# A graph layer's second pass: head sums earlier on VectorE, an exponential read from PSUM, stacked copies on ScalarE

## The chip, the cores and the metric

The kernel runs on one core of a Trainium2 chip. The time is device microseconds of one execution; three runs are given by their median. TensorE is PE, VectorE is DVE, ScalarE is ACT, GpSimd is POOL, and SyncE is SP, whose queue issues the DMAs spoken of here. Each engine works through its own instructions in order and waits on semaphores for the others.

## The reference, cut to what matters

One layer works on 10,000 rows of 1024 numbers. A normalized copy of x feeds a graph convolution and a linear attention with 16 heads of 64; their sum with x is x2. Then:

```python
# attention, per head: phi_q, k_sum and kv come from the first pass
z = jnp.einsum('bhsd,bhd->bhs', phi_q, k_sum)
ctx = jnp.einsum('bhsd,bhde->bhse', phi_q, kv) / (z[..., None] + EPS)
...
# feed-forward on the normalized x2: two gates of silu(a) * b, 32 wide
shared = _swiglu(flat @ w_in.T) @ w_out.T
g_probs = jax.nn.softmax(flat @ wg.T + gb, axis=-1)      # 2 groups
e_logits = flat @ we.T + eb                              # 8 experts, 4 a group
... the two best experts of the best group get weights w_se ...
h = _swiglu(flat @ w1.T)
for e in range(NUM_EXPERTS):
    routed = routed + h * w_se[:, e:e + 1] @ w2[e].T
return (shared + routed).reshape(Bs, Ts, C)
```

The output is x2 plus this feed-forward.

## The kernel before, in words

The rows are cut into 79 tiles of 128. A first pass over the tiles makes the graph product, keys and queries; a middle part adds the edges; the second pass, with which the change deals, makes the rest. Both passes are software pipelines: `step2(t)` on each engine handles several tiles at different stages, and steps 6 to 73 are a loop on the device with four steps written out in its body.

In step t the second pass holds tile m = t+2 (z and the scaled phi), t (`mix`: the attention's product, in two halves of 512 columns), p = t-1 (second layer norm, `xn2`, split into an upper and a lower half in 16 bits), o = t-2 (`gate_in`, `gate_out`: the feed-forward's gates from `fin`) and r = t-3 (`ffn`: the feed-forward's last products, and the output).

- DVE in step t: `mixed(p, 1)` (L1282 adds the attention's half to x2, L1285 takes statistics), the layer norm's statistics (up to L1349), `gate_in` (L1292 to L1300: logits, expert scores and the silu's exponent into one tile `exb`), the lower half of `xn2` (L1354, waits for ACT's upper half L729), `mixed(t, 0)`, the z chain for tile m (L1362 sums each head's 64 columns, L1365 scales, L1367 takes the reciprocal), the lower half of the turned gates (L1370), `gate_out` (L1311 to L1334: sigmoids, ranks of the experts, weights, and `sh3`, three stacked pieces of the shared gate), the lower half of the scaled phi (L1377) and the output's sum (L1382, twice).
- ACT in step t: `xn2` (L725), its upper half (L729), the exponential over all of `exb` (L732), copies of the turned gates (L736, L738), 16 scalings of phi's heads by 1/z (L744) and the upper half of the result (L748).
- POOL in step t: the product of phi with the summed keys (L600) for tile t+2, then the layer norm's power (L603, L605).
- PE in step t: first half of mix, transposes of the gates (L953, L955), second half of mix, ffn, fin. The products are three each, of upper and lower halves (L841 to L843).
- SP in step t: the transposing DMA of phi's halves for tile t+1 (L481), the load of phi for tile t+3 (L462), the loads of x2 (L468), the transposing DMA of `xn2` (L497), the store of the output for tile t-3 (L503). The store waits for the last L1382, so the queue comes to the next step's L481 only after it.

The chained instructions of `gate_in` and `gate_out` each wait for the one before by the semaphore `gate_chain` (the helper `do`).

Of the kernel before, what the change touches and what calls it, by code (L numbers as in the profile page):

```python
# [65 lines left out]
def gps_layer(nc, x, src, dst, gnn_W, gnn_b, Wq, Wk, Wv, Wo, w_in, w_out, w1, w2, wg, we, gb, eb, out):  # L66
# [31 lines left out]
    with ExitStack() as ctx:  # L98
# [3 lines left out]
        def sem(name):  # L102
            return ctx.enter_context(nc.semaphore(name))
# [216 lines left out]
        gate_chain = sem("gate_chain")  # L320
        gate_exp = sem("gate_exp")
        h_turned, h_hi, h_lo = sem("h_turned"), sem("h_hi"), sem("h_lo")
        ffn_done = sem("ffn_done")
# [48 lines left out]
        E_INDEX = 2 * ET + 4  # L372
        GATE_EXP, GATE_READ, GATE_N = 9, 13, 27

# [236 lines left out]
        def _(act):  # L611
# [107 lines left out]
            def step2(t):  # L719
                now, post, last = t.within(NT), (t - 1).within(NT), (t - 3).within(NT)  # L720
                p, o, r, m = t - 1, t - 2, t - 3, t + 2
                if post:
                    act.wait_ge(rstd2_ready, count_of(p, 2, 2))
                    wait(act, n_lo, count_of(o, 1, 1))
                    act.activation(xn2[:, :], xp[p.slot(R2)], ACT.Identity, bias=mv2[:, 0:1], scale=mv2[:, 1:2])\  # L725
                       .then_inc(xn2_ready, 1)
                    act.wait_ge(xn2_ready, count_of(p, 1, 1))
                    wait(act, n_turned, count_of(o, 16, 16))
                    act.activation(ns[:, 0, :], xn2[:, :], ACT.Copy).then_inc(n_hi, 1)  # L729
                if o.within(NT):  # L730
                    act.wait_ge(gate_chain, count_of(o, GATE_N, GATE_EXP))
                    act.activation(exb[:, :], exb[:, :], ACT.Exp).then_inc(gate_exp, 1)  # L732
                if last:
                    act.wait_ge(h_turned, count_of(r, 1, 1))
                    wait(act, ffn_done, count_of(t - 4, 2, 2))
                    act.activation(hwT_hi[:, :, :].rearrange("p c n -> p (c n)"), ps[:, 1, 0:2 * P], ACT.Copy)\  # L736
                       .then_inc(h_hi, 1)
                    act.activation(sh3T[:, :], ps[0:3 * HID, 1, 2 * P:3 * P], ACT.Copy).then_inc(h_hi, 1)  # L738
                if m.within(NT):
                    f = phi[m.slot(2)]  # L740
                    act.wait_ge(z_chain, count_of(m, 3, 3))
                    for k in range(H):
                        head = f[:, k * DH:(k + 1) * DH]
                        o_ = act.activation(head, head, ACT.Copy, scale=z16[:, k:k + 1])  # L744
                    o_.then_inc(a_ready, 1)
                    act.wait_ge(a_ready, count_of(m, 1, 1))
                    wait(act, a_turned, count_of(m - 1, 16, 16))
                    act.activation(as_[:, 0, :], f, ACT.Copy).then_inc(a_hi, 1)  # L748

            walk2(act, step2, pair)  # L750


        @block.tensor
        def _(pe):
# [190 lines left out]
            def step2(t):  # L945
# [4 lines left out]
                if last:  # L950
                    pe.wait_ge(gate_chain, count_of(r, GATE_N, GATE_N))
                    for g in range(NGRP):
                        pe.transpose(ps[:, 1, g * P:(g + 1) * P],  # L953
                                     hw[:, g * EPG:(g + 1) * EPG, :].rearrange("p e h -> p (e h)"), ident[:, :])
                    pe.matmul(ps[0:3 * HID, 1, 2 * P:3 * P], sh3[:, :].bitcast(F32), ident[:, :],  # L955
                              start=True, stop=True).then_inc(h_turned, 1)
# [13 lines left out]
                if post:  # L970
                    pe.wait_ge(n_turned, count_of(p, 16, 16))
                    if o.within(NT):
                        pe.wait_ge(gate_chain, count_of(o, GATE_N, GATE_READ))
                    for c in range(C):
# [8 lines left out]
        def _(dve):  # L983
# [303 lines left out]
            def gate_in(p):  # L1287
# [6 lines left out]
                do(dve.tensor_scalar(gs[:, 1:2], gs[:, 0:1], 0.0, None, ALU.is_gt))  # L1294
                do(dve.scalar_tensor_tensor(exb[:, 0:1], gs[:, 0:1], -1.0, gs[:, 0:1], ALU.mult, ALU.min))
                do(dve.scalar_tensor_tensor(v8[:, :], pen_a[:, :], gs[:, 1:2], pen_b[:, :], ALU.mult, ALU.add))
                do(dve.tensor_tensor(v8[:, :], v8[:, :], lg[:, NGRP:], ALU.add))
                do(dve.tensor_reduce(gs[:, 2:3], v8[:, :], AX_X, ALU.max))
                do(dve.tensor_scalar(exb[:, 1 + NSIL:], v8[:, :], gs[:, 2:3], None, ALU.subtract))
                do(dve.tensor_scalar(exb[:, 1:1 + NSIL].rearrange("p (k h) -> p k h", k=2),  # L1300
                                     f[:, 0:4 * HID].rearrange("p (k h) -> p k h", k=2)[:, :, 0:HID],
                                     f_ninv, 80.0, ALU.mult, ALU.min))

            def gate_out(p):
# [4 lines left out]
                pe8 = exb[:, 1 + NSIL:]  # L1309
                dve.wait_ge(gate_exp, count_of(p, 1, 1))  # L1310
                do(dve.tensor_scalar(rec[:, :], exb[:, 0:1 + NSIL], 1.0, None, ALU.add))  # L1311
                do(dve.reciprocal(rec[:, :], rec[:, :]))
                do(dve.scalar_tensor_tensor(hs2, ab[:, :, 0:HID], f_inv,
                                            rec[:, 1:].rearrange("p (k h) -> p k h", k=2), ALU.mult, ALU.mult))
                do(dve.scalar_tensor_tensor(hs2, ab[:, :, HID:2 * HID], f_inv, hs2, ALU.mult, ALU.mult))
# [10 lines left out]
                do(dve.reciprocal(gs[:, 4:5], gs[:, 3:4]))  # L1326
                do(dve.tensor_tensor(gs[:, 5:6], gs[:, 4:5], rec[:, 0:1], ALU.mult))
                do(dve.tensor_scalar(rank[:, :], rank[:, :], gs[:, 5:6], None, ALU.mult))
                wait(dve, h_turned, count_of(p - 1, 1, 1))
                do(dve.tensor_tensor(hw[:, :, :], hs[:, None, HID:].to_broadcast([P, NEXP, HID]),  # L1330
                                     rank[:, :, None].to_broadcast([P, NEXP, HID]), ALU.mult))
                do(dve.tensor_copy(sh3[:, 0:HID], hs[:, 0:HID]))
                do(dve.tensor_tensor(sh3[:, HID:2 * HID], hs[:, 0:HID], sh3[:, 0:HID].bitcast(F32), ALU.subtract))
                do(dve.tensor_copy(sh3[:, 2 * HID:], hs[:, 0:HID]))  # L1334

            def step2(t):
# [13 lines left out]
                if gate:  # L1350
                    gate_in(o)
                if post:
                    dve.wait_ge(n_hi, count_of(p, 1, 1))
                    dve.tensor_tensor(ns[:, 1, :], xn2[:, :], ns[:, 0, :], ALU.subtract).then_inc(n_lo, 1)  # L1354
                if now:
                    mixed(t, 0)
                if ahead:
# [51 lines left out]
```

## Time and profile before

| | before |
|---|---|
| median of 3 runs | 2961.84 us (2961.56 to 2962.69) |
| profiled execution, own time | 2969.85 us |
| span of the profiled execution | 2968.1 us |
| PE busy | 88% of the span |
| DVE busy | 68% |
| ACT busy | 49% |
| POOL busy | 14% |

The shares run over both passes and the middle. The second pass takes the span from about 1540 us on. In a timeline row the first number is the start in us from the span's start, the second how long the instruction took; the bracket at the end says how long the engine stood idle ahead of it and what released it. An instruction that is issued and then held by something other than a semaphore shows as a long one, not as idle time. PE's rows overlap, as its products are pipelined.

### The profile page before, as it was taken

What the parts mean: (1) busy time and instruction counts of PE and PEld (TensorE: products, weight loads), DVE (VectorE), ACT (ScalarE), POOL (GpSimd) and SP (SyncE); (2) the same over time, 40 slices, a digit from 0 to 9 for tenths busy, and PEclk for the clock granted to TensorE, in tenths of its full rate; (3) what the DMA queues carried; (4) which work ended last, traced back from release to release, by engine and by line L of the source; (5) the groups of instructions that cost most, each with busy time, mean ns of one, the idle gap of its engine ahead of it and who ended that gap; (6) DMA issues with size and microseconds to landing.
All of it is one profiled execution on the core that took longest, in us unless ns stands there. A gap on an engine that the chain in (4) does not pass through costs nothing.

```text
span 2968.1 us, 52522 instructions
## 1 busy us (share of the span) xinstructions
PE 2623.7 (88%) x16414; PEld 1556.3 (52%) x16414; DVE 2010.3 (68%) x4750; ACT 1463.7 (49%) x2927; POOL 413.3 (14%) x536
## 2 busy tenths in 40 slices
PE   5799999999999999986379888888888888889897
PEld 4455555655555655552135555555555555555554
DVE  6585555555555555553148888888888888888887
ACT  1466666666666666652134444444444444444442
POOL 2000000000000000006531111111111111111110
PEclk9799999999999999998689999999999999999999
DMA  4365555555555555547666555555555555555553
GB/s 133 104 206 165 170 170 170 177 173 167 169 168 171 177 174 166 169 146 152 124 135 142 142 142 142 142 142 142 142 142 142 142 142 142 142 142 142 142 144 86
DMA packets 621397, 447.29 MB, mean 151 GB/s; under 512 B 520666, under 2 KB 520666, under 8 KB 621140
## 3 DMA queue, kind: packets, MB, share of 16 engines
q1 hardware_dynamic: 612088, 424.07, 52.1%
q0 software_dynamic: 8640, 20.98, 3.8%
q10 hardware_dynamic: 540, 0.98, 0.1%
q14 instruction: 103, 0.84, 0.1%
q8 instruction: 26, 0.43, 0.1%
HBM read 146.38 MB, written 175.31 MB: 108 GB/s over the span
## 4 chain that ended last, share of the span: by engine, by line
issue 42%; DVE 18%; DMA 17%; POOL 8%; SPq 7%; PE 4%; ACT 3%; DVEq 0%; POOLq 0%; ACTq 0%
DMA xreg<-in_x_dram 12%; POOL pa L600 6%; SPq L443 4%; DMA x_mixed_rows<-pa,e_idx 4%; DVE xreg L1160 3%; DVE xs L1139 3%; SPq L448 2%; DVE stats L1119 2%; DVE hb L1152 2%; POOL mv L603 1%; DVE phq L1134 1%; ACT pa L744 1%; DMA pa<-xs 1%; PE ps L841 1%; PE ps L842 1%
## 5 line engine op out<-in xcount | busy, mean ns | idle before, releaser
L841 PE MATMUL ps<-w_hi,pa 128*128 128x512 f16 x2528 | 960.3, 380 | 9.8 <-DMA pa<-xs 9.8
L842 PE MATMUL ps<-w_lo,pa 128*128 128x512 f16 x2528 | 960.1, 380 | 0.0
L843 PE MATMUL ps<-w_hi,pa 128*128 128x512 f16 x2528 | 959.7, 380 | 0.0
L744 ACT ACTIVATE pa<-pa,z 128x64 f32<-128x64 f32 x1264 | 310.7, 334 | 416.1 <-DVE z L1367 416.1
L1119 DVE BATCH_NORM_STATS2 stats<-xreg 128x6 f32<-128x512 f32 x158 | 101.6, 685 | 468.4 <-DMA xreg<-in_x_dram 468.3
L843 PEld LDWEIGHTS ps<-w_hi,pa 128*128 128x128 f16 x2528 | 247.9, 98 | 299.6 <-issue 2.5
L841 PEld LDWEIGHTS ps<-w_hi,pa 128*128 128x128 f16 x2528 | 247.7, 98 | 273.2 <-DMA pa<-xs 10.3
L842 PEld LDWEIGHTS ps<-w_lo,pa 128*128 128x128 f16 x2528 | 247.8, 98 | 264.4 <-issue 2.0
L725 ACT ACTIVATE m<-r,mv 128x1024 f32<-128x1024 f32 x79 | 98.0, 1241 | 448.2 <-POOL mv L605 448.2
L667 ACT ACTIVATE pa<-ps,sc 128x512 f32<-128x512 f32 x158 | 107.1, 678 | 395.7 <-PE ps L843 395.7
L841 PE MATMUL ps<-w_hi,hwT_hi 128*128 128x512 f32 x316 | 147.8, 468 | 163.2 <-DVE hwT_lo L1370 120.3
L600 POOL TENSOR_TENSOR pa<-pa,ksb 128x1024 f32<-128x1024 f32 x79 | 186.0, 2354 | 387.0 <-DMA pa<-phi_q_rows 386.9
L543 POOL TENSOR_TENSOR mv_slot<-mv_slot,mhalf 128x1 f32<-128x1 f32 x79 | 42.8, 542 | 1198.7 <-DVE mv_slot L1128 1198.7
L841 PEld LDWEIGHTS ps<-w_hi,hwT_hi 128*128 128x128 f32 x316 | 68.8, 218 | 213.4 <-issue 195.1
L1354 DVE TENSOR_TENSOR m<-m 128x1024 f16<-128x1024 f32 x79 | 96.8, 1225 | 105.6 <-ACT m L729 105.6
L874 PE MATMUL ps<-pa 128*128 128x129 f32 (+1 forms) x1264 | 159.4, 278 | 0.3 <-DVE pa L1134 0.2
L603 POOL TENSOR_TENSOR mv<-mv,mhalf 128x1 f32<-128x1 f32 x79 | 42.8, 542 | 809.7 <-DVE mv L1349 809.7
L1134 DVE SCALAR_TENSOR_TENSOR phq<-ps,sc,phq 128x512 f32<-128x512 f32 x158 | 118.2, 748 | 54.1 <-ACT phq L671 54.0
L874 PEld LDWEIGHTS ps<-pa 128*128 128x128 f32 (+1 forms) x1264 | 147.3, 191 | 1.8 <-DVE pa L1134 1.1
L841 PE MATMUL ps<-wk_hi,pa 128*128 128x128 f16 x632 | 111.6, 221 | 35.0 <-DMA pa<-xs 34.0
L842 PE MATMUL ps<-w_lo,hwT_hi 128*128 128x512 f32 x316 | 140.8, 446 | 0.0
L843 PE MATMUL ps<-w_hi,hwT_lo 128*128 128x512 f32 x316 | 140.2, 444 | 0.0
(240 smaller groups left out, 5012.7 us busy)
## 6 DMA issues: line engine op xcount, KB each, us to landing
xreg<-in_x_dram SPq DMA_DIRECT2D x78, 512.0 KB, 5.0
phi_q_rows<-phq SPq DMA_DIRECT2D x78, 512.0 KB, 3.6
h_rows<-hb SPq DMA_DIRECT2D x78, 512.0 KB, 2.6
x_mixed_rows<-xreg SPq DMA_DIRECT2D x156, 256.0 KB, 2.3
pa<-phi_q_rows SPq DMA_DIRECT2D x78, 512.0 KB, 3.6
xreg<-x_mixed_rows SPq DMA_DIRECT2D x156, 256.0 KB, 4.0
out_dram<-r SPq DMA_DIRECT2D x78, 512.0 KB, 3.0
r<-in_L_gnn_W_dram SPq DMA_DIRECT2D x1, 4096.0 KB, 14.6
```

What stands on the lines that cost most here:

```text
L443: sp.dma_start_transpose(xT[n.slot(R1)].rearrange("p k c n -> p (k c) n"), xs.rearrange("p k n -> p (k n)")).then_inc(x_turned, 16)
L600: pool.tensor_tensor(f, f, ksb[:, :], ALU.mult).then_inc(z_product, 1)
L667: act.activation(o, kq_bank(t, j), ACT.Relu, scale=q_ninv).then_inc(kq_exp, 1)
L725: act.activation(xn2[:, :], xp[p.slot(R2)], ACT.Identity, bias=mv2[:, 0:1], scale=mv2[:, 1:2])\
L744: o_ = act.activation(head, head, ACT.Copy, scale=z16[:, k:k + 1])
L841: pe.matmul(o, l_hi, r_hi, start=start, stop=False)
L842: pe.matmul(o, l_hi, r_lo, start=False, stop=False)
L843: return pe.matmul(o, l_lo, r_hi, start=False, stop=stop)
L874: mm = pe.matmul(bank(4 + c // 3)[:, (c % 3) * (P + 1):(c % 3 + 1) * (P + 1)], phi1[s][0:rows, c * P:(c + 1) * P], xn1[s][0:rows, c, :], s ...
L1119: o = dve.bn_stats(stats[:, h, :], xin[s][:, h * HALF:(h + 1) * HALF])
L1134: dve.scalar_tensor_tensor(o, kq_bank(t, j), s_s, o, ALU.add, ALU.max).then_inc(kq_read, 1)
L1354: dve.tensor_tensor(ns[:, 1, :], xn2[:, :], ns[:, 0, :], ALU.subtract).then_inc(n_lo, 1)
```

## The change

In `gate_in` the last instruction (L1300, the silu's exponent with a clamp at 80) goes; ACT now takes the exponential of the 64 columns straight from PSUM with the scale built in, in one activation, and that of the other nine columns of `exb` in a second; the clamp becomes a minimum with 1e30 in L1311. The z chain stands ahead of L1354. The two copies of `sh3` (L1332, L1334) become one activation at the end of ACT's step, and the difference between them (L1333) stands behind L1377, without the chain. PE waits for both pieces ahead of its transposes, and for the exponentials ahead of fin.

```diff
-        GATE_EXP, GATE_READ, GATE_N = 9, 13, 27
+        GATE_EXP, GATE_HS, GATE_N = 8, 12, 23
...
                 if o.within(NT):
+                    act.wait_ge(fin_done, count_of(o, 1, 1))
                     act.wait_ge(gate_chain, count_of(o, GATE_N, GATE_EXP))
-                    act.activation(exb[:, :], exb[:, :], ACT.Exp).then_inc(gate_exp, 1)
+                    act.activation(exb[:, 0:NSIL].rearrange("p (k h) -> p k h", k=2),
+                                   bank(0)[:, 0:4 * HID].rearrange("p (k h) -> p k h", k=2)[:, :, 0:HID], ACT.Exp,
+                                   scale=f_ninv).then_inc(gate_exp, 1)
+                    act.activation(exb[:, NSIL:], exb[:, NSIL:], ACT.Exp).then_inc(gate_exp, 1)
...
+                if o.within(NT):
+                    act.wait_ge(gate_chain, count_of(o, GATE_N, GATE_HS))
+                    wait(act, h_turned, count_of(r, 1, 1))
+                    act.activation(sh3[:, :].rearrange("p (k h) -> p k h", k=3)[:, 0:3:2, :],
+                                   hs[:, None, 0:HID].to_broadcast([P, 2, HID]), ACT.Copy).then_inc(sh_hi, 1)
...
                     pe.wait_ge(gate_chain, count_of(r, GATE_N, GATE_N))
+                    pe.wait_ge(sh_hi, count_of(r, 1, 1))
+                    pe.wait_ge(sh_lo, count_of(r, 1, 1))
...
-                        pe.wait_ge(gate_chain, count_of(o, GATE_N, GATE_READ))
+                        pe.wait_ge(gate_chain, count_of(o, GATE_N, GATE_HS))
+                        pe.wait_ge(gate_exp, count_of(o, 2, 2))
...
-                do(dve.tensor_scalar(exb[:, 1:1 + NSIL].rearrange("p (k h) -> p k h", k=2),
-                                     f[:, 0:4 * HID].rearrange("p (k h) -> p k h", k=2)[:, :, 0:HID],
-                                     f_ninv, 80.0, ALU.mult, ALU.min))
...
-                dve.wait_ge(gate_exp, count_of(p, 1, 1))
-                do(dve.tensor_scalar(rec[:, :], exb[:, 0:1 + NSIL], 1.0, None, ALU.add))
+                dve.wait_ge(gate_exp, count_of(p, 2, 2))
+                do(dve.tensor_scalar(rec[:, :], exb[:, 0:1 + NSIL], BIG, 1.0, ALU.min, ALU.add))
...
-                do(dve.tensor_copy(sh3[:, 0:HID], hs[:, 0:HID]))
-                do(dve.tensor_tensor(sh3[:, HID:2 * HID], hs[:, 0:HID], sh3[:, 0:HID].bitcast(F32), ALU.subtract))
-                do(dve.tensor_copy(sh3[:, 2 * HID:], hs[:, 0:HID]))
...
-                if post:
-                    dve.wait_ge(n_hi, count_of(p, 1, 1))
-                    dve.tensor_tensor(ns[:, 1, :], xn2[:, :], ns[:, 0, :], ALU.subtract).then_inc(n_lo, 1)
-                if now:
-                    mixed(t, 0)
                 if ahead:
                     f = phi[m.slot(2)]
...
                     dve.reciprocal(z16[:, :], z16[:, :]).then_inc(z_chain, 1)
+                if post:
+                    dve.wait_ge(n_hi, count_of(p, 1, 1))
+                    dve.tensor_tensor(ns[:, 1, :], xn2[:, :], ns[:, 0, :], ALU.subtract).then_inc(n_lo, 1)
+                if now:
+                    mixed(t, 0)
...
+                if gate:
+                    dve.wait_ge(sh_hi, count_of(o, 1, 1))
+                    dve.tensor_tensor(sh3[:, HID:2 * HID], hs[:, 0:HID], sh3[:, 0:HID].bitcast(F32), ALU.subtract)\
+                       .then_inc(sh_lo, 1)
```

On DVE, between `gate_in` and the first instruction of `gate_out`, before. `exb` holds what is to be exponentiated, `z` the head sums, `m` the halves of `xn2`, `rec` the sigmoids' denominators:

```order
L1299 TENSOR_SCALAR exb<-v,gs 128x8
L1300 TENSOR_SCALAR exb<-ps,sc 128x64
L1354 TENSOR_TENSOR m<-m 128x1024
L1282 SCALAR_TENSOR_TENSOR r<-ps,sc,xreg 128x512
L1285 BN_STATS stats<-r 128x6
L1362 TENSOR_REDUCE z<-pa 128x16
L1365 TENSOR_SCALAR z<-z,sc 128x16
L1367 RECIPROCAL z<-z 128x16
L1370 TENSOR_TENSOR hwT_lo<-ps,hwT_hi 128x256
L1311 TENSOR_SCALAR rec<-exb 128x65
```

The same place of the changed kernel, whose line numbers are about 10 higher here:

```order
L1312 TENSOR_SCALAR exb<-v,gs 128x8
L1364 TENSOR_REDUCE z<-pa 128x16
L1367 TENSOR_SCALAR z<-z,sc 128x16
L1369 RECIPROCAL z<-z 128x16
L1372 TENSOR_TENSOR m<-m 128x1024
L1295 SCALAR_TENSOR_TENSOR r<-ps,sc,xreg 128x512
L1298 BN_STATS stats<-r 128x6
L1377 TENSOR_TENSOR hwT_lo<-ps,hwT_hi 128x256
L1321 TENSOR_SCALAR rec<-exb 128x65
```

The three rows of z moved ahead of the lower half of `xn2`, and the exponent's row is gone.

On ACT, one step before, from the exponential on (`sh` is `sh3`, `pa` holds phi):

```order
L732 ACTIVATE exb<-exb 128x73
L736 ACTIVATE hwT_hi<-ps 128x256
L738 ACTIVATE sh3T<-ps 96x128
L744 ACTIVATE pa<-pa,z 128x64 x16
L748 ACTIVATE xs<-pa 128x1024
```

And in the changed kernel:

```order
L734 ACTIVATE exb<-ps,sc 128x64
L737 ACTIVATE exb<-exb 128x9
L741 ACTIVATE hwT_hi<-ps 128x256
L743 ACTIVATE sh3T<-ps 96x128
L749 ACTIVATE pa<-pa,z 128x64 x16
L753 ACTIVATE xs<-pa 128x1024
L757 ACTIVATE sh<-hs 128x2x32
```

One more exponential stands ahead of the copies of the turned gates, and a copy stands last.

On DVE, the end of the step, before (`hw` and `sh` are the weighted gates that PE transposes next, `r` the output):

```order
L1330 TENSOR_TENSOR hw<-hs,rank 128x256
L1332 CAST sh<-hs 128x32
L1333 TENSOR_TENSOR sh<-hs,sh 128x32
L1334 CAST sh<-hs 128x32
L1377 TENSOR_TENSOR xs<-pa,xs 128x1024
L1382 TENSOR_TENSOR r<-ps,r 128x512 x2
```

And in the changed kernel:

```order
L1338 TENSOR_SCALAR rank<-rank,gs 128x8
L1340 TENSOR_TENSOR hw<-hs,rank 128x256
L1384 TENSOR_TENSOR xs<-pa,xs 128x1024
L1387 TENSOR_TENSOR sh<-hs,sh 128x32
L1393 TENSOR_TENSOR r<-ps,r 128x512 x2
```

The two casts are gone from DVE, and the difference stands behind the lower half of phi.

## Rows read from the trace of the kernel before

**Rows 1.** Page, part 1: busy us (share of the span) and instructions.

```profile
PE 2623.7 (88%) x16414; PEld 1556.3 (52%) x16414; DVE 2010.3 (68%) x4750; ACT 1463.7 (49%) x2927; POOL 413.3 (14%) x536
```

**Rows 2.** Timeline, DVE, one step: start us, us, line, operation, [idle before <-releaser].

```profile
2303.08 0.74 DVE L1282 SCALAR_TENSOR_TENSOR r<-ps,sc,xreg 128x512 f32<-128x512 f32 x1
...
2307.11 0.28 DVE L1300 TENSOR_SCALAR exb<-ps,sc 128x64 f32<-128x64 f32 x1
...
2308.54 1.23 DVE L1354 TENSOR_TENSOR m<-m 128x1024 f16<-128x1024 f32 x1 [1.15 <-ACT m L729]
...
2311.07 1.20 DVE L1362 TENSOR_REDUCE z<-pa 128x16 f32<-128x1024 f32 x1
2312.31 1.11 DVE L1365 TENSOR_SCALAR z<-z,sc 128x16 f32<-128x16 f32 x1
2313.45 0.25 DVE L1367 RECIPROCAL z<-z 128x16 f32<-128x16 f32 x1
2313.63 0.36 DVE L1370 TENSOR_TENSOR hwT_lo<-ps,hwT_hi 128x256 fp32r<-128x256 f32 x1
2313.90 0.18 DVE L1311 TENSOR_SCALAR rec<-exb 128x65 f32<-128x65 f32 x1
...
2318.17 0.18 DVE L1332 CAST sh<-hs 128x32 fp32r<-128x32 f32 x1
...
2318.94 1.23 DVE L1377 TENSOR_TENSOR xs<-pa,xs 128x1024 f16<-128x1024 f32 x1
2320.09 1.28 DVE L1382 TENSOR_TENSOR r<-ps,r 128x512 f32<-128x512 f32 x2
2321.28 0.74 DVE L1282 SCALAR_TENSOR_TENSOR r<-ps,sc,xreg 128x512 f32<-128x512 f32 x1
```

**Rows 3.** Timeline, DVE and POOL, another step.

```profile
2210.73 0.74 DVE L1282 SCALAR_TENSOR_TENSOR r<-ps,sc,xreg 128x512 f32<-128x512 f32 x1
...
2214.47 0.28 DVE L1300 TENSOR_SCALAR exb<-ps,sc 128x64 f32<-128x64 f32 x1
...
2219.20 2.34 POOL L600 TENSOR_TENSOR pa<-pa,ksb 128x1024 f32<-128x1024 f32 x1 [5.55 <-DMA pa<-phi_q_rows]
...
2219.90 1.67 DVE L1365 TENSOR_SCALAR z<-z,sc 128x16 f32<-128x16 f32 x1
```

**Rows 4.** Timeline, DVE, the step without a product on POOL.

```profile
2890.69 0.74 DVE L1282 SCALAR_TENSOR_TENSOR r<-ps,sc,xreg 128x512 f32<-128x512 f32 x1
...
2899.83 0.23 DVE L1365 TENSOR_SCALAR z<-z,sc 128x16 f32<-128x16 f32 x1
...
2907.85 0.74 DVE L1282 SCALAR_TENSOR_TENSOR r<-ps,sc,xreg 128x512 f32<-128x512 f32 x1
```

**Rows 5.** Groups by line, 1700 to 2900 us: busy us, mean ns | idle before.

```profile
L1365 DVE TENSOR_SCALAR z<-z,sc 128x16 f32<-128x16 f32 x66 | 78.0, 1181 | 2.3
```

**Rows 6.** Timeline, SP's DMA queue and POOL, the step of rows 2.

```profile
2303.39 0.36 SPq L503 DMA_DIRECT2D out_dram<-r  x1
2304.05 3.04 SPq L481 DMA_TRANSPOSE pa<-xs  x1
2307.41 0.33 SPq L462 DMA_DIRECT2D pa<-phi_q_rows  x1
...
2311.05 2.34 POOL L600 TENSOR_TENSOR pa<-pa,ksb 128x1024 f32<-128x1024 f32 x1 [5.05 <-DMA pa<-phi_q_rows]
```

**Rows 7.** Timeline, ACT, the step of rows 2.

```profile
2308.34 0.25 ACT L732 ACTIVATE exb<-exb 128x73 f32<-128x73 f32 x1
...
2313.74 3.93 ACT L744 ACTIVATE pa<-pa,z 128x64 f32<-128x64 f32 x16 [4.72 <-DVE z L1367]
```

**Rows 8.** Timeline, PE: mix starts, ffn after idle, the next mix.

```profile
2320.59 0.38 PE L841 MATMUL ps<-w_hi,pa 128*128 128x512 f16 x1
...
2332.09 0.47 PE L841 MATMUL ps<-w_hi,hwT_hi 128*128 128x512 f32 x1 [0.54 <-issue]
...
2336.86 0.38 PE L841 MATMUL ps<-w_hi,pa 128*128 128x512 f16 x1
```

More of the change, by code:

```diff
@@ L321, in gps_layer @@
         gate_exp = sem("gate_exp")
+        sh_hi, sh_lo = sem("sh_hi"), sem("sh_lo")
         h_turned, h_hi, h_lo = sem("h_turned"), sem("h_hi"), sem("h_lo")
@@ L1294, in gate_in @@
                 do(dve.tensor_scalar(gs[:, 1:2], gs[:, 0:1], 0.0, None, ALU.is_gt))
-                do(dve.scalar_tensor_tensor(exb[:, 0:1], gs[:, 0:1], -1.0, gs[:, 0:1], ALU.mult, ALU.min))
+                do(dve.scalar_tensor_tensor(exb[:, NSIL:1 + NSIL], gs[:, 0:1], -1.0, gs[:, 0:1], ALU.mult, ALU.min))
                 do(dve.scalar_tensor_tensor(v8[:, :], pen_a[:, :], gs[:, 1:2], pen_b[:, :], ALU.mult, ALU.add))
@@ L1309, in gate_out @@
                 pe8 = exb[:, 1 + NSIL:]
-                dve.wait_ge(gate_exp, count_of(p, 1, 1))
-                do(dve.tensor_scalar(rec[:, :], exb[:, 0:1 + NSIL], 1.0, None, ALU.add))
+                dve.wait_ge(gate_exp, count_of(p, 2, 2))
+                do(dve.tensor_scalar(rec[:, :], exb[:, 0:1 + NSIL], BIG, 1.0, ALU.min, ALU.add))
                 do(dve.reciprocal(rec[:, :], rec[:, :]))
                 do(dve.scalar_tensor_tensor(hs2, ab[:, :, 0:HID], f_inv,
-                                            rec[:, 1:].rearrange("p (k h) -> p k h", k=2), ALU.mult, ALU.mult))
+                                            rec[:, 0:NSIL].rearrange("p (k h) -> p k h", k=2), ALU.mult, ALU.mult))
                 do(dve.scalar_tensor_tensor(hs2, ab[:, :, HID:2 * HID], f_inv, hs2, ALU.mult, ALU.mult))
@@ L1326, in gate_out @@
                 do(dve.reciprocal(gs[:, 4:5], gs[:, 3:4]))
-                do(dve.tensor_tensor(gs[:, 5:6], gs[:, 4:5], rec[:, 0:1], ALU.mult))
+                do(dve.tensor_tensor(gs[:, 5:6], gs[:, 4:5], rec[:, NSIL:], ALU.mult))
                 do(dve.tensor_scalar(rank[:, :], rank[:, :], gs[:, 5:6], None, ALU.mult))
```

## The prediction

> **What bounds the kernel now.** I read the page's busy shares first, then the groups by line of the second pass, then one step of VectorE (DVE) instruction by instruction, and last SP and GpSimd (POOL) over the same step. By the page PE is busy 88% and DVE 68% of the whole span [rows 1]. That points at PE, but it is an average over two passes. The step of DVE shows another picture. Call S the start of L1282 for the lower half, at 2303.08; the next one is at 2321.28, so this step takes 18.20 us, and in it DVE shows a single wait, 1.15 us ahead of L1354 [rows 2]. Over the 37 steps from 2210.73 [rows 3] to 2890.69 [rows 4] the mean is 679.96/37 = 18.38 us.
>
> DVE is not as busy as it looks. L1365 works on 16 columns and takes 1181 ns on average over 66 instructions [rows 5]; in the one step in which POOL multiplies nothing it takes 0.23 [rows 4]. In the step above it ends at 2312.31 + 1.11 = 2313.42, and POOL's product L600 at 2311.05 + 2.34 = 2313.39 [rows 2, 6]. In another step the ends are 2221.57 and 2221.54 [rows 3]. L1365 cannot run until POOL's product is over; no semaphore does this, so the profile books the wait as busy time.
>
> So the loop that sets the step runs through other engines. The last L1382 lets SP store the output (L503, S+0.31), transpose (L481, S+0.97), and load phi (L462, S+4.33); POOL's product starts when the load has landed, S+7.97, and ends at S+10.31 [rows 6]. Only then does DVE get past L1365, and 7.86 us later the next step begins. The visible wait at L1354 is not on this path: DVE reaches L1365 at S+9.23, 1.08 us before the product ends. The step without a product checks this: 2907.85 - 2890.69 = 17.16 us [rows 4].
>
> **The change, part by part.** All times are relative to S.
>
> The z chain (L1362, L1365, L1367) moves ahead of L1354. It starts where L1300 stood, S+4.03 [rows 2]. L1362 takes 1.24 to the next start, L1365 0.23 [rows 4] since POOL is idle there, with 0.03 to the next, and L1367 0.18 to the next: 1.68 in all. L1354 then starts at S+5.71, against S+5.46 before, when xn2's upper half came from ScalarE (ACT). The 1.15 wait is filled, with 0.25 over. From L1354 the order is as before up to L1285, so 2.53 later (2308.54 to 2311.07) comes L1370, and 0.27 after that L1311, the first instruction of gate_out: S+8.51, against S+10.82 before.
>
> What happens to L1311 decides the sum. It is a one-source instruction with 65 columns from SBUF to SBUF, and it now meets POOL's product, which still runs from S+7.97 to S+10.31 because SP's chain hangs on S alone. No row of before shows the two together. From below, it is not held and ends at S+8.70; from above, it is held like L1365 and ends 0.03 behind the product, at S+10.34. I take the second: L1311 takes 0.18 on 65 columns, just as the copy L1332 does on 32 [rows 2], so it passes its columns twice as fast or more; and it is of L1365's kind, one source and two scalars, SBUF to SBUF.
>
> The Trainium skill (SBUF — State Buffer, "SBUF: two separate sides") says that a VectorE instruction in a two-port mode and a GpSimd instruction shut each other out for a whole instruction. By L1365 the trace agrees, 0.03 us behind the product. VectorE: DVE Perf Modes ("What auto-detection actually checks") wants one source and outermost sizes both even or equal; 65 and 65 are equal, so by that rule L1311 waits and the time is the forecast below; with a lock on L1365 alone it would be the first rival's.
>
> So the lock moves from L1365 to L1311, and the gain is only what no longer stands behind it. Before, from the end of L1365 to the next S: 7.86. Two things leave. From L1365's end (2313.42) to L1311's end (2313.90 + 0.18 = 2314.08) 0.66: L1367, L1370 and L1311's own time now lie ahead of or under the product. From L1332's start to L1377's start 0.77 (2318.17 to 2318.94), of which L1333 comes back behind L1377 with about 0.2. Saved: 0.66 + 0.77 - 0.20 = 1.23. The step is 10.31 + 0.03 + 6.63 = 16.97.
>
> L1300 (0.28) is worth nothing by itself: it lay ahead of the lock. ACT gets one more exponential and one copy of 64 columns, about 0.25 each by L732, which ran at S+5.26 [rows 7]. The two copies of turned head sums behind it go 0.25 later, and L1370 wants them only at S+8.24. The new copy (sh) stands behind the 16 scalings L744, which ran at S+10.66 because z came late [rows 7] and can now start near S+6.3. It needs an instruction of gate_out that lies before L1332's old place, that is before 10.34 + 4.09 = S+14.43, so it is over by S+14.7, and L1333 wants it 1.15 behind L1377's start, at S+15.58. With that cover gone it costs what it is late. L1377's small wait for ACT goes. Of PE's new waits, the one for the exponentials ends near S+5.8, while fin follows the products that wait for L1370; the one for L1333 ends at S+15.8, and a half of mix, 24 products of 512 columns, lies between fin and the transposes that want it. On SP the transposition L497 goes out 0.25 later with n_lo, and what is queued behind it, L503, waits for the step's end anyway. The exponential that now reads PSUM waits for fin_done, for which DVE's L1292 ahead of it has waited already.
>
> Not every step is held. The load lands late in some: in the step from 2210.73 the product starts at 2219.20, S+8.47, while L1300 stood at S+3.74 [rows 3], so L1311 would come at 3.74 + 1.68 + 2.53 + 0.27 = S+8.22, ahead of it, and pass. By this comparison 10 of the 73 steps like it pass. In such a step DVE would need 8.22 + 0.19 + 6.63 = 15.04, less than PE: from one first product of mix to the next PE takes 2336.86 - 2320.59 = 16.27, of which 0.54 is idle, so 15.73 [rows 8]. Held it would take 10.81 + 0.03 + 6.63 = 17.47. A pass is worth 1.7 more.
>
> **Sum.** 74 steps have gate, product and z chain: 74 x 1.23 = 91. Ten passes: 17. The last five steps, with no product, about 3 together (1.4 in the first of them, some 0.4 in the others, whose copies go). 111 us. The profiled execution took 2969.85 with 1.75 outside its span, 0.27% above the median of the runs; I take the 111 from the median: 2961.84 - 111 = 2851.
>
> **Rivals.**
> - L1311 is not held (the lock hits L1365 for another reason). Then DVE needs 15.3 and PE sets the step at 15.73: (18.38 - 15.73) x 74 = 196, with the last steps 200, 2762 us. It is also what one gets by counting every microsecond of waiting that goes. For it: no row shows L1311 held. Against: its speed.
> - Slower. L1362 needs POOL's product. If that product were the one of the same step, L1362 would now wait from S+4.03 to S+10.31 and drag L1354 and all behind it: L1311 would end near 10.31 + 1.68 + 2.53 + 0.27 + 0.19 = S+14.98, the step would take 14.98 + 6.63 = 21.6, and the kernel 74 x 3.4 = 252 us more, 3214. Any step in which the product ends after S+4.03 of its own reader decides it. Against: L1362 starts at 2311.07, when the running product is 0.02 old, and ran without a wait [rows 2, 6], so it reads one that ended a step earlier.
> - No change: the load lands later by what DVE wins. It took 3.64 from issue to product here [rows 6], and in the other step the product began 0.5 later after S [rows 3]; a load of 4.87 in every step would eat the 1.23. Nothing in the change makes it longer, but a shorter step packs the same bytes closer.
>
> **How the numbers follow.** Held as forecast 0.80, L1311 free 0.12, slower 0.04, no change 0.04. The forecast case alone spans no passes (2961.84 - 94 = 2868) to thirty (2961.84 - 145 = 2817), and with 0.15 us a step for L1333's place and ACT's new instructions up to 2880. Since passes depend on 0.2 us either way, and the first rival lies on the same side, the range goes from 2758, just past that rival, to 2882. Within 0.2% (6 us) is about what a measurement cannot tell from no change: faster 0.92, same 0.04, slower 0.04.
>
> **What would show it.** Right: the counterpart of L1365 at 0.23 us; that of L1311 near 1.9 us in most steps, ending 0.03 behind POOL's product; no wait ahead of L1354; steps of 17.0, a few near 15.8. Wrong: L1311 still at 0.19 with the product running, or L1354's counterpart starting well after S+5.7, or PE waiting ahead of the transposes.

## The result, and the profile after

The changed kernel takes 2839.62 us (median of 4 runs, 2836.76 to 2840.86) against 2961.7 us for the kernel before beside it (median of 4 runs, 2960.83 to 2962.69): a ratio of 0.9586, interval 0.957 to 0.9603. The profiled execution took 2840.2 us, 1.7 of them outside its span. The forecast was 2851 us.

The page of the changed kernel, part 1 (busy us, share of the span, instructions), to be laid beside [rows 1]:

```profile
PE 2579.1 (91%) x16414; PEld 1524.7 (54%) x16414; DVE 2010.9 (71%) x4513; ACT 1486.1 (52%) x3085; POOL 415.6 (15%) x536
```

DVE has 237 instructions fewer (three in each of 79 steps) and is as busy as before, 2010.9 us against 2010.3. Work went, but held time came back in another place. The step shows where. This is DVE's timeline over one step of the changed kernel, as in [rows 2]; S is 2308.91:

```profile
2308.91 0.74 DVE L1295 SCALAR_TENSOR_TENSOR r<-ps,sc,xreg 128x512 f32<-128x512 f32 x1
...
2312.80 1.22 DVE L1364 TENSOR_REDUCE z<-pa 128x16 f32<-128x1024 f32 x1 [0.19 <-DVE exb L1312]
2314.06 0.23 DVE L1367 TENSOR_SCALAR z<-z,sc 128x16 f32<-128x16 f32 x1
2314.33 0.25 DVE L1369 RECIPROCAL z<-z 128x16 f32<-128x16 f32 x1
2314.49 1.16 DVE L1372 TENSOR_TENSOR m<-m 128x1024 f16<-128x1024 f32 x1
...
2316.96 0.41 DVE L1377 TENSOR_TENSOR hwT_lo<-ps,hwT_hi 128x256 fp32r<-128x256 f32 x1
2317.28 2.08 DVE L1321 TENSOR_SCALAR rec<-exb 128x65 f32<-128x65 f32 x1
2319.39 0.56 DVE L1322 RECIPROCAL rec<-rec 128x65 f32<-128x65 f32 x1
...
2323.43 1.22 DVE L1384 TENSOR_TENSOR xs<-pa,xs 128x1024 f16<-128x1024 f32 x1
2324.58 0.18 DVE L1387 TENSOR_TENSOR sh<-hs,sh 128x32 fp32r<-128x32 f32 x1
2324.68 1.28 DVE L1393 TENSOR_TENSOR r<-ps,r 128x512 f32<-128x512 f32 x2
2325.88 0.74 DVE L1295 SCALAR_TENSOR_TENSOR r<-ps,sc,xreg 128x512 f32<-128x512 f32 x1
```

SP's DMA queue and POOL over the same step, as in [rows 6]:

```profile
2309.21 0.36 SPq L504 DMA_DIRECT2D out_dram<-r  x1
2309.87 3.04 SPq L482 DMA_TRANSPOSE pa<-xs  x1
2313.24 0.33 SPq L463 DMA_DIRECT2D pa<-phi_q_rows  x1
...
2316.93 2.38 POOL L601 TENSOR_TENSOR pa<-pa,ksb 128x1024 f32<-128x1024 f32 x1 [5.11 <-DMA pa<-phi_q_rows]
```

The old L1365 is now L1367 and takes 0.23, as it should on 16 columns. The old L1311 is now L1321. It starts at 2317.28, 0.35 after POOL's product, and ends at 2319.36, 0.05 after the product's end at 2319.31. It held up DVE for 2.08 us where 0.18 is its work [rows 2]. The product comes where it came before, S+8.02 against S+7.97 [rows 6], because SP's chain hangs on S. The step is 2325.88 - 2308.91 = 16.97.

Groups by line of the changed kernel from 1700 to 2780 us (busy us, mean ns of one, idle before) say that this is the rule, to be compared with [rows 5]:

```profile
L1321 DVE TENSOR_SCALAR rec<-exb 128x65 f32<-128x65 f32 x64 | 126.3, 1973 | 0.0
...
L1367 DVE TENSOR_SCALAR z<-z,sc 128x16 f32<-128x16 f32 x64 | 15.0, 234 | 2.3
```

L1365's 1181 ns have become 234 on L1367, and L1321 has 1973 where L1311 had 0.18 us. The list of DVE's waits over the same stretch (us in total, times, longest) has one row:

```profile
DVE z L1364 <- DVE exb L1312: 11.9, 61, 0.2
```

The wait for ACT ahead of the lower half of xn2, 1.15 in [rows 2], is gone. From the start 1533.81 of L1295 to 2764.78 there are 73 steps, 16.86 us each; before, 73 steps from 1545.69 to 2890.69 [rows 4] took 18.42 each. That is 1.56 a step, 114 us.

### The profile page after: what moved, and what is told of

It is laid out like the page before. It is cut to its first block, busy times and chain, and to the rows that moved or that the text cites. A ratio compares the mean times of both kernels' runs of the same rounds, so it can differ in the third digit from the quotient of the medians.

```text
span 2838.5 us, 52434 instructions
## 1 busy us (share of the span) xinstructions
PE 2579.1 (91%) x16414; PEld 1524.7 (54%) x16414; DVE 2010.9 (71%) x4513; ACT 1486.1 (52%) x3085; POOL 415.6 (15%) x536
## 4 chain that ended last, share of the span: by engine, by line
DVE 50%; DMA 17%; issue 14%; PE 8%; SPq 8%; ACT 2%; DVEq 1%; POOL 1%; POOLq 0%; ACTq 0%
DMA xreg<-in_x_dram 13%; SPq L444 5%; DVE rec L1321 5%; DVE r L1295 4%; DVE xreg L1173 3%; DVE xs L1152 3%; DVE z L1364 3%; DVE r L1393 3%; DMA x_mixed_rows<-pa,e_idx 3%; SPq L449 2%; DVE stats L1132 2%; DVE stats L1298 2%; DVE hb L1165 2%; PE ps L851 2%; PE ps L852 2%
## 5 line engine op out<-in xcount | busy, mean ns | idle before, releaser
L851 PE MATMUL ps<-w_hi,hwT_hi 128*128 128x512 f32 x316 | 133.2, 422 | 85.2 <-DVE hwT_lo L1377 57.2
L1321 DVE TENSOR_SCALAR rec<-exb 128x65 f32<-128x65 f32 x79 | 143.8, 1820 | 0.0
L1364 DVE TENSOR_REDUCE z<-pa 128x16 f32<-128x1024 f32 x79 | 96.4, 1220 | 59.0 <-POOL pa L601 45.5
L851 PEld LDWEIGHTS ps<-w_hi,hwT_hi 128*128 128x128 f32 x316 | 60.1, 190 | 130.9 <-issue 109.3
L1147 DVE SCALAR_TENSOR_TENSOR pa<-ps,sc,pa 128x512 f32<-128x512 f32 x158 | 117.3, 742 | 16.6 <-ACT pa L672 16.6
```

The costliest lines, as they stand in the source:

```text
L851: pe.matmul(o, l_hi, r_hi, start=start, stop=False)
L1147: dve.scalar_tensor_tensor(o, kq_bank(t, j), s_s, o, ALU.add, ALU.max).then_inc(kq_read, 1)
L1321: do(dve.tensor_scalar(rec[:, :], exb[:, 0:1 + NSIL], BIG, 1.0, ALU.min, ALU.add))
L1364: dve.tensor_reduce(z16[:, :], f.rearrange("p (h d) -> p h d", d=DH), AX_X, ALU.add)\
```

## Experiments

Seven kernels were run, in two sessions. Beside the first four the kernel before took 2964.24 us (13 runs), beside the last three 2963.09 us (7 runs); ratios are against these.

**The z chain put back (e1).** Everything of the change is kept but its place for z.

```diff
                     gate_in(o)
+                if post:
+                    dve.wait_ge(n_hi, count_of(p, 1, 1))
+                    dve.tensor_tensor(ns[:, 1, :], xn2[:, :], ns[:, 0, :], ALU.subtract).then_inc(n_lo, 1)
+                if now:
+                    mixed(t, 0)
                 if ahead:
...
                     dve.reciprocal(z16[:, :], z16[:, :]).then_inc(z_chain, 1)
-                if post:
-                    dve.wait_ge(n_hi, count_of(p, 1, 1))
-                    dve.tensor_tensor(ns[:, 1, :], xn2[:, :], ns[:, 0, :], ALU.subtract).then_inc(n_lo, 1)
-                if now:
-                    mixed(t, 0)
```

> The changed kernel with the z chain put back behind mixed(t, 0); the exponential from PSUM and the stacked copies on ScalarE stay. Theory (the step hangs on GpSimd's product through a held instruction): L1365's counterpart is held to about S+10.3 again, z comes late, ScalarE's 16 scalings and the upper half end near S+15.7 as before, so the casts that went from VectorE leave an open wait ahead of the lower half of phi; step about 18.3, time 2935 to 2960. Rival (VectorE's own work sets the step): the casts and the exponent keep their worth of 0.44 + 0.28 us a step against the kernel before, about 2908.

Measured: 2959.49 us (2957.11 to 2961.01, 10 runs), ratio 0.9985 (0.9976 to 0.9995). So three instructions fewer on DVE are worth some 5 us without the move, at the upper end of what the theory gave. Two groups of this kernel from 1700 to 2900 us, z's scaling and the first instruction of gate_out:

```profile
L1372 DVE TENSOR_SCALAR z<-z,sc 128x16 f32<-128x16 f32 x65 | 74.9, 1153 | 2.3
...
L1321 DVE TENSOR_SCALAR rec<-exb 128x65 f32<-128x65 f32 x66 | 12.1, 184 | 0.0
```

and DVE's waits in the same stretch (us in total, times, longest):

```profile
DVE m L1361 <- ACT m L730: 110.1, 65, 1.7
DVE xs L1384 <- ACT xs L753: 53.4, 66, 0.8
```

The lock is on z's scaling again, and the one on `rec` is gone: it is the place in the queue that decides which instruction meets the product. The second wait shows why the two copies taken off DVE bring nothing here. z comes late, so ACT's 16 scalings and its upper half of phi come late, and DVE waits 53.4/66 = 0.81 us for them where the copies stood. From `rec`'s end to the output's sum the mean over the steps of the loop is 6.10, against 6.00 before.

**The z chain alone (e2).** The kernel before, with only this edit:

```diff
                     gate_in(o)
-                if post:
-                    dve.wait_ge(n_hi, count_of(p, 1, 1))
-                    dve.tensor_tensor(ns[:, 1, :], xn2[:, :], ns[:, 0, :], ALU.subtract).then_inc(n_lo, 1)
-                if now:
-                    mixed(t, 0)
                 if ahead:
...
                     dve.reciprocal(z16[:, :], z16[:, :]).then_inc(z_chain, 1)
+                if post:
+                    dve.wait_ge(n_hi, count_of(p, 1, 1))
+                    dve.tensor_tensor(ns[:, 1, :], xn2[:, :], ns[:, 0, :], ALU.subtract).then_inc(n_lo, 1)
+                if now:
+                    mixed(t, 0)
```

> The kernel before with only the z chain moved ahead of the lower half of xn2. Theory: the wait moves from L1365 to L1311, and what no longer stands behind it is worth 0.66, with the small wait at L1377 0.8 us a step; step about 17.6, time about 2903 (2893 to 2915). Rival (both waits on VectorE that the move fills were on the path): 1.31 for the wait ahead of L1354 and 0.95 at L1365, 2.2 us a step, about 2797.

Measured: 2904.15 us (2903.27 to 2908.1), ratio 0.9797 (0.978 to 0.9813), 60 us faster. Its groups from 1700 to 2850 us:

```profile
L1311 DVE TENSOR_SCALAR rec<-exb 128x65 f32<-128x65 f32 x65 | 103.2, 1588 | 0.0
...
L1360 DVE TENSOR_SCALAR z<-z,sc 128x16 f32<-128x16 f32 x65 | 15.2, 234 | 2.3
```

The move shifts the hold from 16 columns to 65 in the old code too. The exponent, which still stands on DVE here, makes L1311 come 0.4 later after S on the mean (8.75 against 8.37), so its hold is shorter (1588 against 1973) and its end, 0.05 behind the product, the same.

**`rec` read from PSUM (e3).** If the hold comes of L1321's having both ends in SBUF, an instruction with its source in PSUM should pass. ACT writes the 64 silu exponentials into free columns of the PSUM bank that holds fin, and DVE reads them there; the 65th column gets an instruction of its own.

```diff
-        GATE_EXP, GATE_HS, GATE_N = 8, 12, 23
+        GATE_EXP, GATE_HS, GATE_N = 8, 13, 24
...
-                    act.activation(exb[:, 0:NSIL].rearrange("p (k h) -> p k h", k=2),
+                    act.activation(bank(0)[:, 256:256 + NSIL].rearrange("p (k h) -> p k h", k=2),
                                    bank(0)[:, 0:4 * HID].rearrange("p (k h) -> p k h", k=2)[:, :, 0:HID], ACT.Exp,
...
-                do(dve.tensor_scalar(rec[:, :], exb[:, 0:1 + NSIL], BIG, 1.0, ALU.min, ALU.add))
+                do(dve.tensor_scalar(rec[:, 0:NSIL], bank(0)[:, 256:256 + NSIL], BIG, 1.0, ALU.min, ALU.add))
+                do(dve.tensor_scalar(rec[:, NSIL:], exb[:, NSIL:1 + NSIL], 1.0, None, ALU.add))
                 do(dve.reciprocal(rec[:, :], rec[:, :]))
```

> The changed kernel with the 64 silu exponentials written by ScalarE into PSUM (columns 256 to 319 of bank 0), so that the first instruction of gate_out reads PSUM; its 65th column becomes an instruction of its own. Theory: an instruction that reads PSUM is not held, VectorE is free until the ranks (two SBUF inputs, which were held in the two steps that passed), and the step falls to 15.5 to 15.9, where PE begins to bound it: 2755 to 2780. Rival (the product holds whatever VectorE does, or something else sets the step): no change or 0.2 us a step more for the extra instruction, 2840 to 2855.

Measured: 2744.52 us (2742.0 to 2745.71), ratio 0.9256 (0.9241 to 0.9272). It beats both kernels, the changed one by 95 us, and lies 10 us below the theory's 2755 to 2780. Its groups from 1700 to 2690 us, `rec`, its 65th column and the first instruction of the ranks:

```profile
L1321 DVE TENSOR_SCALAR rec<-ps 128x64 f32<-128x64 f32 x63 | 13.5, 215 | 0.0
L1322 DVE TENSOR_SCALAR rec<-exb 128x1 f32<-128x1 f32 x63 | 9.7, 153 | 2.1
...
L1330 DVE TENSOR_TENSOR gt<-exb 128x64 f32<-128x64 f32 x64 | 27.6, 431 | 2.2
```

All waits of PE and DVE there, and all engines' busy time (us, then PE, PEld, DVE, ACT, POOL, each with its count, PE's granted clock as a share of full speed, DMA share, GB/s):

```profile
DVE z L1365 <- DVE exb L1312: 11.7, 60, 0.2
...
DVE m L1373 <- ACT m L730: 1.7, 1, 1.7
...
PE ps L851 <- DVE hwT_lo L1378: 0.5, 2, 0.3
...
PE ps L851 <- issue: 0.2, 1, 0.2
```

```profile
1700.00:2690.00 990.00, 989.33 (x5739) 584.09 (x5738) 912.53 (x2614) 511.25 (x1520) 194.99 (x191) 1.00 0.67 167
```

L1321 takes 0.215 in the very place where it took 1.97, so with its source in PSUM it is not held. An operand in SBUF alone does not bring the hold either: L1322, of L1321's old kind but one column wide, takes its 0.153 beside the product as apart from it. And the hold is not gone. It has moved to the ranks, whose first instruction, L1330, takes 431 ns here and 225 in the changed kernel.

Over 74 steps from 1519.44 to 2667.85 the mean is 15.52. PE is busy 989.33 of 990 us and waits three times, so it has no room left. But no row shows that it sets the step: DVE waits for PE nowhere in that stretch. In 61 of the stretch's 62 steps DVE's own rows give the length to 0.03 us: 15.31, of which 0.2 is the wait at L1365, and the time for which the ranks are held, 0.431 - 0.225 = 0.21 on the mean.

**Three tiny instructions ahead of `rec` (e5).** Three one-column instructions, whose result nobody reads, are added to the changed kernel where DVE is held anyway.

```diff
-        GATE_EXP, GATE_HS, GATE_N = 8, 12, 23
+        GATE_EXP, GATE_HS, GATE_N = 8, 15, 26
...
                 dve.wait_ge(gate_exp, count_of(p, 2, 2))
+                for _ in range(3):
+                    do(dve.tensor_scalar(gs[:, 6:7], gs[:, 0:1], 0.0, None, ALU.is_gt))
                 do(dve.tensor_scalar(rec[:, :], exb[:, 0:1 + NSIL], BIG, 1.0, ALU.min, ALU.add))
```

> The changed kernel with three tiny chained VectorE instructions of one column ahead of the first of gate_out (no part of the result uses them). Theory: they take 0.6 us that the held instruction hides, so steps stay at 16.8; but the loop's body on VectorE is longer again, and if its length is why the turn of the loop cost VectorE about 0.8 us in the kernel before and nothing in the changed one, that comes back once in four steps and the instruction queue moves more packets than 24: 2840 plus 13. Rival 1 (VectorE's own work counts): 0.6 us a step, 2884. Rival 2 (the turn's cost has another cause): 2840.

Measured: 2864.4 us (2859.99 to 2866.67), ratio 0.9659 (0.9642 to 0.9675): 25 us slower than the changed kernel, where the theory had 13 and the rivals 44 and nothing. The three are hidden: in each of 73 steps `rec` still ends 0.04 to 0.07 after the product. Two views show what else came. The instruction queue in part 3 of the page (packets, MB, share), which the changed kernel has as

```profile
q14 instruction: 24, 0.20, 0.0%
```

and this one as

```profile
q14 instruction: 104, 0.85, 0.1%
```

and DVE's waits from 1700 to 2780 us:

```profile
DVE r L1295 <- issue: 8.6, 15, 0.8
DVE gs L1338 <- DVE gs L1337: 4.6, 16, 0.3
DVE gs L1311 <- DVE v L1310: 4.3, 15, 0.3
DVE gt L1334 <- DVE eq L1333: 3.6, 15, 0.3
```

Each comes 15 or 16 times in that stretch, in which the loop of four steps turns some 16 times: once a turn. None of the four is in the changed kernel. The one at L1311 lies ahead of the hold, where it costs nothing; the other three make (8.6 + 4.6 + 3.6)/15 = 1.1 us a turn, 19 us over the 17 turns of the loop. Two things more separate the two traces, whose executions are 26.5 us apart. The product ends at S+10.40 on the mean, against S+10.33, which is 5 us over 73 steps and of no shown cause; and the two steps of the changed kernel in which `rec` escapes the product, worth 3 us (below), have no counterpart here. Both kernels compute the same with the same waits between the engines; the longer loop body is the likely cause, and its instructions being loaded again on each turn would be in keeping with the 80 packets more, but the trace doesn't tie a packet to a gap.

**The load of phi ahead of the transposing DMA (e6).** This brings the product earlier, so that it ends before `rec`.

```diff
                 n, p, r, b = t + 1, t - 1, t - 3, t + 3
+                if b.within(NT):
+                    until(a_lo, count_of(n, 1, 1))
+                    until(a_hi, count_of(n, 1, 1))
+                    load_phi(b)
                 if n.within(NT):
...
-                if b.within(NT):
-                    until(a_lo, count_of(n, 1, 1))
-                    until(a_hi, count_of(n, 1, 1))
-                    load_phi(b)
```

> The changed kernel with SP issuing the load of phi ahead of the step's transposing DMA instead of behind it. Theory (the lock meets whatever VectorE instruction of the right kind runs beside the product): the product now runs from about S+4.6 to S+7.0, and the z chain's 16-column instruction at S+5.2 is held to S+7.0; the first of gate_out comes at about S+10.0 and is free, so the step is about 16.7 against 16.8: 2815 to 2850, next to no gain. Rival (an earlier product lets VectorE go free): steps fall to PE's 15.5, 2745.

Measured: 2827.67 us (2814.93 to 2840.85, 4 runs), ratio 0.953 (0.9506 to 0.9554), 12 us better than the changed kernel and with a wide spread. The hold moved again, but not to z's scaling, as the theory had it. The lower half of xn2 in the groups from 1700 to 2780 us, which takes 1161 ns in the changed kernel:

```profile
L1372 DVE TENSOR_TENSOR m<-m 128x1024 f16<-128x1024 f32 x64 | 178.5, 2788 | 0.0
```

Two steps in a row of this kernel's timeline, on DVE:

```profile
2298.68 1.16 DVE L1372 TENSOR_TENSOR m<-m 128x1024 f16<-128x1024 f32 x1
...
2314.23 3.27 DVE L1372 TENSOR_TENSOR m<-m 128x1024 f16<-128x1024 f32 x1
```

and on POOL:

```profile
2298.82 3.25 POOL L601 TENSOR_TENSOR pa<-pa,ksb 128x1024 f32<-128x1024 f32 x1 [2.82 <-DMA pa<-phi_q_rows]
...
2314.06 2.35 POOL L601 TENSOR_TENSOR pa<-pa,ksb 128x1024 f32<-128x1024 f32 x1 [2.52 <-DMA pa<-phi_q_rows]
```

In the second step the product starts first, by 0.17, and ends at 2316.41; L1372, with both its inputs in SBUF, ends 1.09 later, about its own 1.16, so it did its work after the product. In the first step L1372 starts first, by 0.14, ends at 2299.84, and now the product is the long one: 3.25, which is 1.02 until L1372's end and 2.23 beyond it. Whoever comes first keeps the other out. Over 74 steps, 57 are of the second kind, 17.17 us each, 14 of the first, 15.54 each; in the other three, at both ends of the pass, it is z's scaling that is held. That the share of the two kinds differs from run to run would fit the spread, but only one run left a trace.

**The copies back on DVE (e7).** The changed kernel with `sh3` made as before, by three instructions behind `hw`:

```diff
-                if o.within(NT):
-                    act.wait_ge(gate_chain, count_of(o, GATE_N, GATE_HS))
-                    wait(act, h_turned, count_of(r, 1, 1))
-                    act.activation(sh3[:, :].rearrange("p (k h) -> p k h", k=3)[:, 0:3:2, :],
-                                   hs[:, None, 0:HID].to_broadcast([P, 2, HID]), ACT.Copy).then_inc(sh_hi, 1)
...
+                do(dve.tensor_copy(sh3[:, 0:HID], hs[:, 0:HID]))
+                do(dve.tensor_tensor(sh3[:, HID:2 * HID], hs[:, 0:HID], sh3[:, 0:HID].bitcast(F32), ALU.subtract))
+                do(dve.tensor_copy(sh3[:, 2 * HID:], hs[:, 0:HID]))
...
-                if gate:
-                    dve.wait_ge(sh_hi, count_of(o, 1, 1))
-                    dve.tensor_tensor(sh3[:, HID:2 * HID], hs[:, 0:HID], sh3[:, 0:HID].bitcast(F32), ALU.subtract)\
-                       .then_inc(sh_lo, 1)
```

> The changed kernel with the three instructions on sh3 back in VectorE's chain at the end of gate_out. Theory: they lie behind the held instruction, so they count in full: 3 x 0.22 less the 0.10 that the difference alone took, 0.56 us a step, 2881 (2870 to 2890), and up to 25 more if VectorE's loop body is long enough again for code to be loaded at each turn. Rival (VectorE has slack there, the copies went for nothing): 2840.

Measured: 2900.57 us (2900.19 to 2903.88), ratio 0.979 (0.9773 to 0.9806), 61 us slower than the changed kernel. Its instruction queue, and DVE's waits ahead of the first instruction of a step from 1700 to 2780 us:

```profile
q14 instruction: 103, 0.84, 0.1%
```

```profile
DVE r L1288 <- issue: 9.5, 9, 1.2
DVE r L1288 <- PE ps L848: 6.8, 6, 1.3
```

In steps without such a gap, from `rec`'s end to the output's sum takes 5.88 instead of 5.32: 0.56 x 74 = 41 us, what the copies' own rows say. The other 20 are for the most part the once-a-turn gaps, which are back as in e5: the two rows are 15 waits, once a turn, 16.3 us together.

**The exponent back on DVE (e8).** The changed kernel with L1300's instruction and one exponential over 73 columns:

```diff
-                    act.activation(exb[:, 0:NSIL].rearrange("p (k h) -> p k h", k=2),
-                                   bank(0)[:, 0:4 * HID].rearrange("p (k h) -> p k h", k=2)[:, :, 0:HID], ACT.Exp,
-                                   scale=f_ninv).then_inc(gate_exp, 1)
-                    act.activation(exb[:, NSIL:], exb[:, NSIL:], ACT.Exp).then_inc(gate_exp, 1)
+                    act.activation(exb[:, :], exb[:, :], ACT.Exp).then_inc(gate_exp, 1)
...
+                do(dve.tensor_scalar(exb[:, 0:NSIL].rearrange("p (k h) -> p k h", k=2),
+                                     f[:, 0:4 * HID].rearrange("p (k h) -> p k h", k=2)[:, :, 0:HID],
+                                     f_ninv, 80.0, ALU.mult, ALU.min))
```

> The changed kernel with VectorE making the clamped exponent again and ScalarE taking one exponential over 73 columns. Theory: the 0.28 us on VectorE lies ahead of the held instruction, which waits 1.9 us anyway: 2840 (2830 to 2850). Rival (VectorE's own work counts): 0.32 us a step, 2863.

Measured: 2841.4 us (2839.05 to 2845.03), ratio 0.9592 (0.9576 to 0.9608), the changed kernel's time within its spread. Its groups from 1700 to 2780 us:

```profile
L1310 DVE TENSOR_SCALAR exb<-ps,sc 128x64 f32<-128x64 f32 x64 | 18.2, 284 | 2.3
...
L1321 DVE TENSOR_SCALAR rec<-exb 128x65 f32<-128x65 f32 x64 | 106.7, 1667 | 0.0
```

The exponent's 0.284 comes, and L1321's hold is 1.973 - 1.667 = 0.306 shorter: ahead of the lock it costs nothing.

## Why the prediction was right, point by point

**The lock moves to `rec`: right.** 72 of the 74 steps show L1321 held, ending 0.04 to 0.07 after the product. e1 and e2 show that the place in the queue decides, e3 that a source in PSUM frees the instruction. The prediction's ground, L1311's speed, was read from two rows of 0.18 each and is thin by itself. It holds all the same: one column takes 0.153 (e3) and 65 take 0.184 (e1), so 64 columns more cost 0.03 us, where they cost an instruction with two sources 0.07 (0.16 for L1327 and 0.23 for L1319 in the kernel before). The first rival, L1321 free, is what e3 makes true by other means: 2744.5, where the rival had 2762, since PE keeps up with steps of 15.52 and the 15.73 of [rows 8] was not its floor.

**The single wait: misread.** In the prediction's step DVE waits twice, not once:

```profile
2305.99 0.16 DVE L1295 SCALAR_TENSOR_TENSOR exb<-gs 128x1 f32<-128x1 f32 x1 [0.31 <-DVE gs L1294]
```

This lies ahead of the lock and costs nothing. It comes once a turn of the loop, and it is why L1300 stood at S+4.03 in this step and at S+3.74 in the one of [rows 3].

**The step of 16.97: right, and partly by luck.** In the sample step, 18.20 fell to 16.97, as forecast. From the product's end to L1321's own end it is 0.05 where it was 0.69 (2313.39 to 2314.08, [rows 2, 6]): 0.64 gained, 0.66 forecast. From there to the start of the output's sum it is 5.32 (2319.36 to 2324.68) where it was 6.01 (2314.08 to 2320.09): 0.69 gained, 0.57 forecast. L1387 costs 0.10 to the next start, not the 0.20 that was set for it. The product ended 0.09 later after S in this step, at S+10.40, which took that back; that these misses cancel to the hundredth is luck. Over 73 steps the product ends at S+10.33 on the mean, against S+10.34 before.

**The ten passes: mis-sized.** The sum has 17 us for steps in which `rec` comes ahead of the product. There were two, because the product never came later than S+8.53 while `rec` comes at S+8.38 in most steps, not 8.22: L1364 waits 0.19 for the instruction ahead of it. And a pass is not worth 1.7. One of the two, on DVE:

```profile
1557.99 0.18 DVE L1321 TENSOR_SCALAR rec<-exb 128x65 f32<-128x65 f32 x1
1558.21 0.56 DVE L1322 RECIPROCAL rec<-rec 128x65 f32<-128x65 f32 x1
...
1559.44 1.34 DVE L1329 TENSOR_TENSOR gt<-exb 128x64 f32<-128x64 f32 x1
```

and POOL's product in it:

```profile
1558.30 2.39 POOL L601 TENSOR_TENSOR pa<-pa,ksb 128x1024 f32<-128x1024 f32 x1 [5.63 <-DMA pa<-phi_q_rows]
```

`rec` runs free, and four instructions later the first one of the ranks, with two inputs from SBUF, is held instead: it ends at 1560.78, 0.09 after the product, where it takes 0.23 otherwise. Such a step took 16.03, not 15.73. With the product's end at S+10.92, a held one would have taken 10.92 + 0.05 + 5.32 + 1.20 = 17.49, so a pass is worth 1.5, and the two 3 us. The prediction put only one kind of instruction under the lock. The Trainium skill (SBUF — State Buffer, "SBUF: two separate sides") has the second kind as well: an instruction with two SBUF inputs contends with a GpSimd instruction that reads SBUF. The trace agrees, here and on L1372 in e6.

**The turn of the loop: not in the sum.** Before, every fourth step was longer at its end; one such place of the kernel before, the output's sum and the next step's first instruction:

```profile
2338.09 1.28 DVE L1382 TENSOR_TENSOR r<-ps,r 128x512 f32<-128x512 f32 x2
...
2340.19 0.75 DVE L1282 SCALAR_TENSOR_TENSOR r<-ps,sc,xreg 128x512 f32<-128x512 f32 x1 [0.81 <-issue]
```

That is 2.10 from start to start, where [rows 2] have 2321.28 - 2320.09 = 1.19. After, it is 1.20 at the most in every step. So 0.8 us a turn are won, over 17 turns some 14 us, and by e5 this and the smaller gaps hang on a few instructions more or less in the loop. e1 has no such gap either; there ACT's lateness takes back 0.10 x 74 = 7 of the 14, and 5 are seen. The forecast took the sample step's 1.23 for each of 74 steps and had the turn nowhere.

**The account.** Means over the 73 steps, before and after (the two passes left out in the first two): from the product's end to that of `rec` 0.70 and 0.05; from there to the output's sum 6.00 and 5.32; from there to the next step 1.39 and 1.20 (the turn's 0.8 spread over four steps); the product's end 10.34 and 10.33. With 0.04 for the two passes that is 0.65 + 0.68 + 0.19 + 0.01 + 0.04 = 1.57, against 1.56 measured. The forecast, 111 us, was 11 short of the 122: 14 too much for the passes, 14 missing for the turn, 8 missing for the stretch (0.68 for 0.57), and the rest, some 3, in the pipeline's first and last steps, which were counted at 3 and not taken apart. That the first two cancel is luck. The two traces do not settle the last term: their spans are 129.6 apart, 114.0 of it in the 73 steps, 11.9 ahead of them and 3.7 behind, but the profiled execution before was 8.2 above its median, and no row tells in which stretch.

**The edits at nothing: right in their sum.** The exponent costs nothing ahead of the lock (e8). ACT's additional work is hidden: no wait of DVE names it. The copies are worth next to nothing while z is late (e1) and half of the gain once it isn't (e7): 4.7 us for all but the move, 60 us for the move alone, 122 for both, so the parts don't add up.

**Slower, and no change: excluded.** L1364 starts at 2312.80 while the product of its step has not begun, and waits only 0.19 for DVE itself. The load took 2316.93 - 2313.24 = 3.69 from issue to product, against 3.64 before [rows 6].

## What to carry to other kernels

When an instruction takes longer than its size and no semaphore explains it, look for another engine's instruction that ends at the same moment, and then at what comes to stand in its place when it is moved: in this kernel the hold went from z's scaling to `rec`, and in the two steps that escaped it, and in e3, to the ranks. Put beside such a product what doesn't meet it, here an instruction that reads PSUM; that alone was worth 95 us on top of the change, and took the kernel to where PE has no idle time left. And weigh an edit on what is late behind it: the same copies were worth 5 us at the most, or 61.

## What the runs showed of the hardware that was not expected

- The exclusion goes both ways and takes in instructions with two SBUF inputs: 2.79 against 1.16 us for 1024 columns of DVE, 3.25 against 2.35 for POOL's product (e6). Not everything from SBUF to SBUF is held: beside a running product DVE's reciprocal of 65 columns takes 0.57 as alone (70 times in e3), its scalar instruction of one column 0.153 (e3) or 0.150 (e5), its statistics over 512 columns 0.695 (14 times in e6). Held were scalar instructions of 16 and 65 columns, and those with two SBUF inputs.
- A few instructions in the loop decide whether each turn costs more. The changed kernel, e1 and e6, as many instructions long on DVE, and e8 and e3, with one more a step, show 24 or 25 packets in the instruction queue and no such gaps. e7, with two more, and e5, e2 and the kernel before, with three more, show 103 or 104 and have them. Between one and two lies the edge here; that a size of the loop's code is behind it was only argued.
- Issued ahead of the transposing DMA and right behind the store, the load of phi is slower: POOL's product began 4.43 us after it (2309.63 to 2314.06 in e6; 4.36 on the mean of 73 steps), where behind the transposing DMA it was 3.69 (2313.24 to 2316.93; 3.75 on the mean). So an issue 3.3 us earlier in the step brought the product only 2.6 forward. Which of the two transfers slows it is not shown.
